# Angle and state arithmetic of the state-space layer from VectorE to GpSimd; transposes ahead of the first layer's matmuls in the second use

**Profiler page.** The page is one execution under the profiler, slowest core; times in us unless marked ns, Lnnn a source line. Parts: engine busy times, 40 slices in busy tenths (PEclk is TensorE's granted clock), DMA queues, the critical chain, the costliest instruction groups (busy, mean ns, idle before and its releaser), DMA issues.

```text
span 123.5 us, 2191 instructions; the slowest of 8 cores (120.8 to 123.5 us)
## 1 busy us (share of the span) xinstructions
PE 109.9 (89%) x720; PEld 96.3 (78%) x720; DVE 94.7 (77%) x336; ACT 70.0 (57%) x182; POOL 51.5 (42%) x85
## 2 busy tenths in 40 slices
PE   6999961999995897699999999899888999999991
PEld 6999951999784775589788798695876898889790
DVE  2998999759999999867757529985975578676452
ACT  5001870399970339529687878714448765965720
POOL 6324296000222897944495565911236203312300
PEclk9999998599999999869999999999999999999999
DMA  2998989995000000000000000000000000000013
GB/s 64 166 230 288 349 177 402 382 356 194 0 0 5 0 0 5 3 0 0 0 5 0 0 0 0 0 5 0 3 0 0 0 5 0 3 0 0 10 61 104
DMA packets 3824, 8.70 MB, mean 70 GB/s; under 512 B 570, under 2 KB 1092, under 8 KB 3524
## 3 DMA queue, kind: packets, MB, share of 16 engines
q1 hardware_dynamic: 3812, 8.56, 22.6%
HBM read 8.03 MB, written 0.52 MB: 69 GB/s over the span
## 4 chain that ended last, share of the span: by engine, by line
PE 53%; DVE 24%; ACT 8%; issue 6%; POOL 5%; POOLq 0%; DVEq 0%
PE T L648 7%; PE A L360 6%; PE BB L557 6%; PE T L540 4%; POOL rstd L963 4%; PE BB L561 4%; PE A L363 3%; PE XA L606 3%; DVE HL L1063 2%; PE BB L621 2%; DVE GL L1063 2%; PE A L355 2%; ACT SQ L824 2%; POOL rstd L957 2%; PE XB L376 2%
## 5 line engine op out<-in xcount | busy, mean ns | idle before, releaser
L963 POOL TENSOR_TENSOR rstd<-ss,mhalf 128x1 f32<-128x1 f32 x24 | 13.6, 582 | 20.9 <-ACT SQ L824 20.8
L360 PE MATMUL A<-W,HH 128*128 128x256 f32 x96 | 16.8, 290 | 1.7 <-DVE HH L1060 1.1
L843 ACT ACTIVATE G<-T,vec,gam 128x256 f32<-128x256 f32 x24 | 12.2, 561 | 8.5 <-PE T L540 8.4
L360 PEld LDWEIGHTS A<-W,HH 128*128 128x128 f32 x96 | 13.3, 189 | 3.0 <-DVE HH L1060 1.4
L957 POOL TENSOR_TENSOR rstd<-ve,mhalf 128x1 f32<-128x1 f32 x16 | 8.8, 574 | 16.3 <-ACT NRM L745 10.5
L1060 DVE CAST GH<-G 128x256 fp32r<-128x256 f32 x26 | 8.8, 347 | 5.9 <-ACT G L843 5.8
L557 PE MATMUL BB<-GH,W 128*128 128x256 f32 x64 | 11.5, 295 | 0.0
L1063 DVE TENSOR_TENSOR GL<-G,GH 128x256 fp32r<-128x256 f32 x24 | 10.8, 486 | 0.0
L363 PE MATMUL A<-W,HL 128*128 128x256 f32 x48 | 10.4, 292 | 0.2 <-POOL HL L952 0.2
L745 ACT ACTIVATE NRM<-X,sbias 128x256 f32<-128x256 f32 x12 | 6.0, 506 | 7.7 <-DVE sbias L1073 7.7
L540 PE MATMUL T<-ident,NRM 128*128 128x128 f32 x48 | 9.3, 293 | 1.0 <-ACT NRM L832 0.8
(11 more groups left out here) (257 smaller groups left out, 287.4 us busy)
## 6 DMA issues: line engine op xcount, KB each, us to landing
QI<-q SPq DMA_DIRECT2D x6, 256.0 KB, 14.5
WF<-scales SPq DMA_DIRECT2D x6, 256.0 KB, 14.4
BN<-lru_b SPq DMA_DIRECT2D x1, 1024.0 KB, 12.4
CT<-lru_c SPq DMA_DIRECT2D x1, 1024.0 KB, 14.9
X<-x SPq DMA_DIRECT2D x2, 256.0 KB, 4.7
WFOLD<-w_fold SPq DMA_DIRECT2D x1, 512.0 KB, 5.6
WGATE<-w_gates SPq DMA_DIRECT2D x1, 512.0 KB, 9.2
WP<-w_p SPq DMA_DIRECT2D x2, 256.0 KB, 9.4
```

The costliest lines, as they stand in the source:

```text
L360: pe.matmul(out, hi[:, k, i * P:(i + 1) * P], W[:, slot, wp, k, :], start=(first and wp == 0), stop=False)
L843: act.activation(G[j][:, c], T[:, c, 0:PT], ACT.Gelu, scale=gam[:, b, c:c + 1], bias=col(V_BET + b, c)).then_inc(g_done, 1)
L963: pool.tensor_tensor(rstd[:, t:t + 1], ss[:, t:t + 1], mhalf[:], ALU.pow).then_inc(ff_rstd, 1)
```

**Old kernel.**

| | before |
|---|---|
| time, median of 3 (us) | 125.17 (125.09 to 126.9) |
| time of the profiled execution (us) | 125.3 |
| its span, slowest core (us) | 123.5 |
| busy: PE, PEld (us) | 109.9, 96.3 |
| busy: DVE, ACT, POOL (us) | 94.7, 70.0, 51.5 |
| instructions: DVE, POOL | 336, 85 |
| 17 to 34 us: PE, DVE, ACT, POOL busy (us) | 13.61, 14.82, 10.80, 4.49 |
| 34 to 50 us: PE, DVE, ACT, POOL busy (us) | 12.78, 15.93, 8.16, 10.00 |
| 95 to 115 us: PE, DVE, ACT, POOL busy (us) | 19.72, 14.47, 13.54, 4.26 |
| mean granted TensorE clock, 17 to 34, 34 to 50, 50 to 62 us | 0.90, 1.00, 0.86 |

**Computes.**

```python
def _L0_attn_b_ref(u_in, x_re, x_im, nu_log, theta_log, gamma_log, B_re, B_im, C_re, C_im, D):
    lam_mod = jnp.exp(-jnp.exp(nu_log))              # 512 states
    theta = jnp.exp(theta_log)
    lam_re = lam_mod * jnp.cos(theta)
    lam_im = lam_mod * jnp.sin(theta)
    gammas = jnp.exp(gamma_log)
    xn_re = lam_re * x_re - lam_im * x_im + gammas * Bu_re
    xn_im = lam_re * x_im + lam_im * x_re + gammas * Bu_im
    return 2.0 * (xn_re @ C_re.T - xn_im @ C_im.T) + u_in @ D.T

def _L0_ffn_ref(x, qweights, scales, biases, lora_a, lora_b, ln_gamma, ln_beta):
    h = x
    for blk in range(3):
        y = _qlora_linear(h, 2 * blk)                # first layer, 256 x 256
        y = gelu(_layernorm(y, ln_gamma[blk], ln_beta[blk]))
        y = _qlora_linear(y, 2 * blk + 1)            # second layer
        h = y + h
    return h

x = x + rnn(_layernorm(x))            # projections, convolution, gates, scan, projection
x = x + _L0_ffn_ref(_layernorm(x))    # first use
x = x + _L0_attn_b_ref(_layernorm(x)) # the state-space layer
x = x + _L0_ffn_ref(_layernorm(x))    # second use, with the same weights
```

**Modification.** The chain of small operations goes from VectorE's generator (`lru_values`, one step at each `beside(lru_chain, ...)`) to GpSimd, where all of it stands in one piece between the last of the RNN's weight splits and the product GI[1][:, 1]. GpSimd gets 18 instructions in `reduce_angles` and 34 in `lru_state`; each is followed by a wait for itself. VectorE's fused scalar_tensor_tensor steps become a tensor_tensor and two tensor_scalar for sine and cosine together, and its reduction becomes additions. In `ffa`, `between()` (in the second use it issues the transposes `fft` of the other pair) comes ahead of the first high shares; in the first use `between` is None.

```diff
@@ ffa, on TensorE
+                if between:
+                    between()
                 for i in range(TPP):
                     high_share(i, 0)
-                if between:
-                    between()
                 for i in range(TPP):
                     high_share(i, 1)
                     low_share(i)
@@ GpSimd
+            def chained(ins):
+                pool_links[0] += 1
+                ins.then_inc(pchain, 1)
+                pool.wait_ge(pchain, pool_links[0])
+            def drop_turns(v, scratch):
+                chained(pool.tensor_scalar(scratch, v, ROUND, None, ALU.add))
+                chained(pool.tensor_scalar(scratch, scratch, -ROUND, None, ALU.add))
+                chained(pool.tensor_tensor(v, v, scratch, ALU.subtract))
+            def reduce_angles():
+                pool.wait_ge(logs_done, 1)
+                pool.tensor_copy(th2[:, 0], th_hi[:].bitcast(F32)).then_inc(pchain, 1)
+                pool_links[0] += 1
+                chained(pool.tensor_tensor(th2[:, 1], logs[:, Z_TH], th_hi[:].bitcast(F32), ALU.subtract))
...
+                chained(pool.tensor_tensor(turn_p[:], theta_of_parts, parts_of_theta, ALU.mult))
+                for _ in range(2):
+                    drop_turns(turn_p[:], turn_s[:])
+                q = turn_p[:, 0]
+                chained(pool.tensor_tensor(q, q, turn_p[:, 1], ALU.add))
+                chained(pool.tensor_tensor(q[:, 0:3], q[:, 0:3], q[:, 3:6], ALU.add))
...
+                drop_turns(small[:, M_TH], small[:, M_Q1])
+                chained(pool.tensor_scalar(small[:, M_TH], small[:, M_TH], 2 * PI, None, ALU.mult))
+            def lru_state():
...
+                for cs, cc in zip(SIN_POLY[2:], COS_POLY[2:]):
+                    chained(pool.tensor_tensor(both, both, twice, ALU.mult))
+                    chained(pool.tensor_scalar(sin, sin, cs, None, ALU.add))
+                    chained(pool.tensor_scalar(cos, cos, cc, None, ALU.add))
...
             rnn_weight_low(3, W_P3, WP3[:])
+            reduce_angles()
+            lru_state()
             pool.wait_ge(w_done, NPAIR)
             pool.wait_ge(u_done, NPAIR)
             pool.tensor_tensor(GI[1][:, 1], GI[1][:, 1], GW[1][:, 1], ALU.mult).then_inc(gi_pool, 1)
@@ VectorE: reduce_angles, lru_state and lru_values are gone, and each of the calls below
-                    beside(lru_chain, 1)
...
-            beside(lru_chain, 4)
...
-            beside(lru_chain, 5)
...
-                beside(lru_chain, CHAIN[2 * b + j])
...
-                    beside(lru_chain, NS)
@@ VectorE, state_rows
                 dve.wait_ge(ld["c"], 16)
+                dve.wait_ge(state_real, 1)
```

More of the change, by code:

```diff
@@ L213, in build_program @@
         q_done, deq_done, minus1_set = sem("q_scaled"), sem("weight_dequantised"), sem("minus_one")
-        state_sum = sem("state_real")
+        state_sum, state_real, pchain = sem("state_summed"), sem("state_real"), sem("pool_chain")
         lru_done, lru_hi, lru_lo = sem("lru_weight_whole"), sem("lru_weight_high"), sem("lru_weight_low")
@@ L989, in g_low @@
                 low(GL[j][:, 1], G[j][:, 1], GH[j][:, 1], g_lo1)
+            pool_links = [0]
+            def chained(ins):
[6 more added lines that the diff above has]
+                chained(pool.tensor_tensor(v, v, scratch, ALU.subtract))
@@ new lines, in reduce_angles @@
+            def reduce_angles():
[3 more added lines that the diff above has]
+                chained(pool.tensor_tensor(th2[:, 1], logs[:, Z_TH], th_hi[:].bitcast(F32), ALU.subtract))
+                theta_of_parts = bass.AP(th2, 0, [*th2[:, 0, 0:1].ap[:1], [SC, 2], [0, NTURN], [1, SC]])
+                parts_of_theta = bass.AP(turn_c, 0, [*turn_c[:, 0:1].ap[:1], [0, 2], [1, NTURN], [0, SC]])
+                pool.wait_ge(id_zero, 3)
+                chained(pool.tensor_tensor(turn_p[:], theta_of_parts, parts_of_theta, ALU.mult))
[4 more added lines that the diff above has]
+                chained(pool.tensor_tensor(q[:, 0:3], q[:, 0:3], q[:, 3:6], ALU.add))
+                chained(pool.tensor_tensor(q[:, 1], q[:, 1], q[:, 2], ALU.add))
+                chained(pool.tensor_tensor(q[:, 0], q[:, 0], q[:, 6], ALU.add))
+                chained(pool.tensor_tensor(small[:, M_TH], q[:, 0], q[:, 1], ALU.add))
+                drop_turns(small[:, M_TH], small[:, M_Q1])
+                chained(pool.tensor_scalar(small[:, M_TH], small[:, M_TH], 2 * PI, None, ALU.mult))
@@ new lines, in lru_state @@
+            def lru_state():
+                ang, z2 = small[:, M_TH], small[:, M_ANG2]
+                cos, sin, mod = small[:, M_COS], small[:, M_SIN], small[:, M_LMOD]
+                t1, t2 = small[:, M_T1], small[:, M_T2]
+                chained(pool.tensor_tensor(z2, ang, ang, ALU.mult))
+                chained(pool.tensor_scalar(sin, z2, SIN_POLY[0], SIN_POLY[1], ALU.mult, ALU.add))
+                chained(pool.tensor_scalar(cos, z2, COS_POLY[0], COS_POLY[1], ALU.mult, ALU.add))
+                both = small[:, M_COS:M_SIN + 1]
+                twice = bass.AP(z2.tensor, z2.offset, [*z2.ap[:1], [0, 2], *z2.ap[1:]])
+                for cs, cc in zip(SIN_POLY[2:], COS_POLY[2:]):
+                    chained(pool.tensor_tensor(both, both, twice, ALU.mult))
+                    chained(pool.tensor_scalar(sin, sin, cs, None, ALU.add))
+                    chained(pool.tensor_scalar(cos, cos, cc, None, ALU.add))
+                chained(pool.tensor_tensor(sin, sin, ang, ALU.mult))
+                pool.wait_ge(lmod, 1)
+                twice = bass.AP(mod.tensor, mod.offset, [*mod.ap[:1], [0, 2], *mod.ap[1:]])
+                chained(pool.tensor_tensor(both, both, twice, ALU.mult))
+                for k, (a, b, op, factor) in enumerate(((Z_XRE, Z_XIM, ALU.subtract, 2.0), (Z_XIM, Z_XRE, ALU.add, -2.0))):
+                    chained(pool.tensor_tensor(t1, cos, states(a), ALU.mult))
+                    chained(pool.tensor_tensor(t2, sin, states(b), ALU.mult))
+                    chained(pool.tensor_tensor(t1, t1, t2, op))
+                    if k == 0:
+                        pool.tensor_scalar(st[:], t1, factor, None, ALU.mult).then_inc(state_real, 1)
+                        pool.wait_ge(state_real, 1)
+                    else:
+                        spread = bass.AP(t1.tensor, t1.offset, [*t1.ap, [0, 2 * LOW_ROW]])
+                        pool.tensor_scalar(st_im[:], spread, factor, None, ALU.mult).then_inc(state_done, 1)
@@ L1168, in exp_logs @@
                 dve.tensor_copy(th_hi[:], logs[:, Z_TH]).then_inc(logs_done, 1)
[L1169 to L1218, removed]
@@ L1227, in state_rows @@
                                          op1=ALU.add).then_inc(state_sum, 1)
-            def lru_values():
-                yield from reduce_angles()
-                yield from lru_state()
             def bias_rows():
@@ L1244, in _ @@
             decay_chain, exp_chain, row_chain, state_chain = softplus(), exp_logs(), bias_rows(), state_rows()
-            lru_chain = lru_values()
             def beside(chain, n):
@@ L1393, in gelu_parts @@
                     high(GH[j][:, c], G[j][:, c], g_hi)
-                    beside(lru_chain, 1 - c)
                     if (use, b, j, c) == (0, NBLK - 1, 1, 0):
@@ L1417, in h_parts @@
                 dve.tensor_scalar(HH[j][:, 1], h_bank(j, 1), h_bias(b, 1), None, ALU.add).then_inc(h_hi1, 1)
-                beside(lru_chain, 1)
                 h_low(use, b, j, 1)
             def chains(n):
-                for _ in range(n):
-                    beside(row_chain, 1)
-                    beside(lru_chain, 1)
+                beside(row_chain, n)
             a_tiles = [bank[:, 0:D] for bank in A]
@@ L1464, in _ @@
             scale_b(1)
-            beside(lru_chain, 3)
             gated(1)
```

**Forecast.** VectorE was taken to hold the path from 17 to 50 us, TensorE to be busy 19.7 of 20 us in the second use. Gains of 0.4, 0.7 and 1.2 us, 2.3 off 125.2, gave 122.9 us, range 120.3 to 126.8.

**After the run.** Run time went up by 5.2%.

The changed kernel takes 131.84 us (131.82 to 131.96) against 125.28 us (the median of four executions; the table above gives 125.17, the median of three): 1.0518 times the time before, with an interval of 1.0478 to 1.0558. It is 5.2% slower.

The account below looks back on a forecast made before the run.

Parts of the forecast that it names:

- the cost of the chain on GpSimd: From the last weight split at 20.7 us: 52 x 0.27 plus 1 us for the wide operations, 15 us.
- the transposes: Second use: transposes and GELU come 0.47 us earlier, NRM just ready in time; four layers give 4 x 0.3 = 1.2 us.
- The cost of one chained operation on GpSimd: About 0.21 us for four elements, from products of 512 and 256 elements, plus about 0.06 for a wait: 0.27 us.
- The slack: GpSimd's product for the second scan moves from 32.2 to about 35.7 us, done at 36.5; last scan wants it at 37.
- The gain ahead of the recurrence: VectorE loses 1.6 us to small operations before the recurrence; GpSimd's idle time and slack cap the gain, credited 0.4 us.
- The strongest way to the other side: Chained GpSimd operation costs 0.40 us, chain ends near 42 us, recurrence waits 6 us, about 129 us; slower by over 2% 0.19.
- The small operation of 1.30 us at 48.05: Four-element operation beside a GpSimd subtraction goes, though the next operation may meet the same wait: 0.7 us gained.

**Why the prediction was wrong.**

Forecast were 122.9 us (range 120.3 to 126.8) and a gain; measured were 131.84 us, 5.2% slower. The step that failed is the cost of the chain on GpSimd: 15 us in the forecast, 20.7 us measured.

The main cause is a hold in GpSimd's program order. The 52 chained operations stand ahead of the product GI[1][:, 1], which the last scan needs, and they ended at 41.6 us; VectorE waited 9.60 us for that product and TensorE 8.38 us behind it. The forecast saw this order, but had the chain short enough to fit. With the same 52 operations on the same engine, but spread over its gaps and the transposes moved as in the change, the kernel took 120.34 us, 3.7% less than before the change. With 12 of them left out, the wait shrank by 3.57 us and the time fell to 124.17 us. That kernel's product starts at 37.86 us, 2.2 us behind the forecast 35.7; 2.2 us less would be about 122 us, so as an estimate the forecast of 122.9 would have been near, had its cost of the chain been right.

The runs split the loss of 131.84 - 125.28 = 6.6 us in three steps, each the difference of two kernels, so that their sum is no check: the transposes -1.7 us (123.5 us with them alone), the chain in one piece +4.1 us (127.6 us for the changed kernel with 22 extra matmuls of zeros in TensorE's wait, less 123.5), the lower clock of some cores +4.2 us (131.84 less 127.62). The +4.1 us is net of what VectorE gains: against the spread chain's 120.34 us the hold costs 127.6 - 120.3 = 7.3 us.

Point by point:

- The cost of one chained operation on GpSimd was put at 0.27 us (0.21 and 0.06 for the wait) and 15 us for the chain. This is the step that failed; it put the contention with VectorE at nothing. Where VectorE stands still, an operation comes every 0.28 to 0.30 us, and the estimate nearly holds (27 operations took 7.9 us). Where VectorE works, it does not: the first 24 operations took from 20.88 to 32.79 us, 0.50 us each. Seven of them have 56 elements and came every 0.65 us, single ones taking up to 0.85, where 1 us in all had been added for the wide ones; the other 17 came every 0.43 us. The last operation of the chain is wide too (256 elements, 0.86 us). The chain took 20.7 us, 0.40 each. The rows that the forecast went by showed such contention only as VectorE's loss (1.30 us for four elements beside a GpSimd subtraction); it works both ways, and a kernel that fills VectorE's time and GpSimd's at once pays on both.
  The Trainium skill, GPSIMD Engine Reference, section Key points, says that GpSimd shares its SBUF interfaces with VectorE, in contention with VectorE instructions that have two SBUF inputs or run in a 2-port mode; the trace agrees, with 0.58 us for one operation beside a VectorE scan and 0.20 with VectorE idle. The same page, section 2.1, asks for a wait on the producer's semaphore where a GpSimd instruction reads partitions that a different core of GpSimd wrote in the instruction before. The chain's operations read and write the same partitions; no run here left its waits out.
- The slack was put at "just before the last scan wants it at 37". That time was itself moved by the change. The small operations that left VectorE had stood in front of the gates' inputs (one of them took 1.29 us at 17.36, and the two splits behind it began at 18.58; they begin at 16.26 now) and of the scans, and without them VectorE was ready for the last scan at 32.7 us. The gain ahead of the recurrence was put at 1.6 us, capped at 0.4; it was 4.1 us (the second pair's scans from 31.94 instead of 36.06 us), all lost in the wait, and for the most part kept once the chain was spread (the two scans from 32.34 us).
- The strongest way to the other side was named as an operation of 0.40 us, a chain to 42 us, a wait of 6 us, 129 us. The 0.40 and the 42 came true; the wait was 9.6, as VectorE came early, and the time without the clock's 4.2 us was 127.6.
- The clock was left out. After an idle time of 8.4 us TensorE came back at 1.2 GHz (granted clock 0.50 to 0.59 from 44 to 48 us on all cores), and two cores of the profiled execution then stayed at 0.81 of the full clock to the end; each of the changed kernel's six executions has two or four cores with a mean clock of 0.84 to 0.85. With an idle time of 4.8 us (12 operations left out), or with the wait partly filled by matmuls of zeros and 5.8 us idle, none did, in four executions each. That adds 4.2 us to the slowest core.
- The small operation of 1.30 us at 48.05 was credited with 0.7 us. The next operation on VectorE met the same wait (1.19 us for two elements), so this gained close to nothing: from the second update of X to the normalised tile it was 4.94 us before (45.19 to 50.13) and 4.73 after (51.23 to 55.96).
- The transposes were put at 4 x 0.3 = 1.2 us. The mechanism was right and the size a little low: 0.38 us a round (3.87 instead of 4.25 us), 1.7 us in all. The low share's matmuls gained too (0.71 to 0.64 us for two), and only the high share's were counted.

**What to carry to other kernels.**

Moving small work to an engine with idle time is safe only if nothing of the critical path stands behind it in that engine's program: ask for each piece which instruction comes next there, and who waits for it. Idle time before an instruction is a budget only for what ends before its need, and that need moves forward when the change frees another engine. Put such a chain down in small portions at places where the engine waits anyway, and read the trace again for each portion, since one lump of 12 operations cost some 2.6 us (0.983 against 0.963 of the time before), where 3 at the same place left no wait behind them.

**What the runs showed of the hardware.**

- GpSimd's small operations (4 or 8 elements on 128 partitions) take 0.20 to 0.23 us with VectorE idle and up to 0.65 us beside it; with a wait on its own semaphore the next starts 0.08 to 0.09 us after the end. From start to start that is 0.29 us for the 8-element operation with VectorE idle and 0.67 beside a scan.
- After the 8.4 us wait and a stretch at 1.2 GHz the granted clock of cores 0 and 1 was 0.81 from 52 us to the end of the kernel, while cores 2 and 3 of the same die had 1.00. In other executions it was another pair, or two pairs. The two kernels that shortened TensorE's idle time (12 operations left out, or matmuls of zeros in the wait) had it in none of eight executions, the changed kernel in six of six. But kernels without a long wait had it too: the kernel before in 2 of 14, with the transposes alone 1 of 5, with the chain spread 2 of 4 and 1 of 4. So the long wait makes it near certain here and is not its only cause, the waits alone do not put the kernels in order, and why it falls on one pair and not on another stays open.
- The Trainium skill, TensorE: Matmul & The Clock Gate, Part 1, names a peak-current limit that takes a whole die to 13/16 of the clock. The trace agrees on the level (0.81), but here it held two cores of a die and not the other two, and in the kernel before all eight cores of the profiled execution ran from 62 to 118 us at 1.00, with TensorE busy 53.5 of 56 us; the measurement decides, and whether this limit is what acted is not shown.
